# Relation 0 by plain products instead of block products, with the list work and the low parts moved to fit

**Profile.** The page is one execution under the profiler, slowest core; times in us unless marked ns, Lnnn a source line. Parts: engine busy times, 40 slices in busy tenths (PEclk is TensorE's granted clock), DMA queues, the critical chain, the costliest instruction groups (busy, mean ns, idle before and its releaser), DMA issues.

```text
span 1570.8 us, 19747 instructions
## 1 busy us (share of the span) xinstructions
PE 1484.0 (94%) x6838; PEld 1206.6 (77%) x6838; DVE 1090.0 (69%) x1613; ACT 492.4 (31%) x748; POOL 818.7 (52%) x692
## 2 busy tenths in 40 slices
PE   6879999989899988997999999999999989999998
PEld 6857777767676765886888888888888777888997
DVE  5676856557767738613879898786676774798986
ACT  5642332242343332332222222222222113334331
POOL 5551276756576651578645455445566644243230
PEclk9989999999999999998999999999999999999999
DMA  6598847748666674766877787777899885542111
GB/s 218 203 340 271 284 131 237 256 143 268 209 219 204 221 251 138 254 242 216 289 239 265 247 274 260 260 258 235 281 363 330 301 297 189 189 168 74 41 41 51
DMA packets 166660, 351.68 MB, mean 224 GB/s; under 512 B 28585, under 2 KB 42144, under 8 KB 166552
## 3 DMA queue, kind: packets, MB, share of 16 engines
q1 hardware_dynamic: 94760, 198.49, 37.3%
q0 software_dynamic: 33056, 83.02, 16.9%
q10 hardware_dynamic: 38736, 68.83, 11.8%
HBM read 269.35 MB, written 93.17 MB: 231 GB/s over the span
## 4 chain that ended last, share of the span: by engine, by line
PE 59%; DVE 15%; issue 9%; DMA 7%; POOL 6%; ACT 3%; ACTq 0%; SPq 0%; POOLq 0%; DVEq 0%
PE ps L2447 26%; PE ps L2470 16%; PE ps L2714 3%; DMA u_sum<-u_rows 3%; PE ps L2765 2%; PE ps L2598 2%; POOL weight_list L1308 2%; PE ps L2723 2%; POOL WL L1241 1%; PE ps L2554 1%; DVE prefix L2103 1%; PE ps L2805 1%; PE ps L2590 1%; DMA edge_words<-in_edge_type 1%; POOL source_rows L1315 1%
## 5 line engine op out<-in xcount | busy, mean ns | idle before, releaser
L2447 PE MATMUL ps<-WH,XTH 128*128 128x512 f32 (+1 forms) x880 | 342.1, 389 | 4.7 <-DVE XTL L1500 4.6
L2447 PE MATMUL ps<-WL,XTH 128*128 128x512 f32 (+1 forms) x880 | 340.1, 387 | 0.0
L2447 PE MATMUL ps<-WH,XTL 128*128 128x512 f32 (+1 forms) x880 | 340.0, 386 | 0.0
L1315 POOL DMA_INDIRECT source_rows<-relation_rows,row_list x180 | 221.0, 1228 | 212.1 <-DVE u_sum L2154 113.8
L2470 PE MATMUL ps<-WH,XTH 128*128 128x512 f32 x700 | 285.8, 408 | 17.4 <-ACT ps L2985 9.2
L2470 PE MATMUL ps<-WH,XTL 128*128 128x512 f32 x700 | 276.6, 395 | 0.0
L2470 PE MATMUL ps<-WL,XTH 128*128 128x512 f32 x700 | 276.6, 395 | 0.0
L1336 POOL DMA_INDIRECT edge_lists<-edge_words x160 | 198.9, 1243 | 56.5 <-issue 42.3
L2447 PEld LDWEIGHTS ps<-WH,XTH 128*128 128x128 f32 x880 | 166.8, 190 | 39.7 <-DVE XTL L1500 6.9
L2447 PEld LDWEIGHTS ps<-WL,XTH 128*128 128x128 f32 x880 | 166.7, 189 | 32.1
L2447 PEld LDWEIGHTS ps<-WH,XTL 128*128 128x128 f32 x880 | 166.4, 189 | 31.8
(11 more groups left out here) (397 smaller groups left out, 2274.7 us busy)
## 6 DMA issues: line engine op xcount, KB each, us to landing
relation_rows<-product_rows ACTq DMA_DIRECT2D x160, 256.0 KB, 4.3
RAW<-in_L_gnn_weight SPq DMA_DIRECT2D x128, 256.0 KB, 5.3
XTH<-x_sums SPq DMA_DIRECT2D x100, 256.0 KB, 3.7
XTL<-x_sums SPq DMA_DIRECT2D x100, 256.0 KB, 4.9
weight_sums<-in_L_gnn_weight SPq DMA_DIRECT2D x40, 256.0 KB, 4.9
weight_differences<-in_L_gnn_weight SPq DMA_DIRECT2D x40, 256.0 KB, 5.7
u_rows<-u_sum SPq DMA_DIRECT2D x20, 512.0 KB, 6.0
RAW<-in_L_gnn_w_gate SPq DMA_DIRECT2D x32, 256.0 KB, 4.8
```

The lines of the kernel that those rows point to most:

```text
L1315: return g.indirect_dma_start(out=XG[:, slot, :].bitcast(F32), out_offset=None, in_=y_d[group], in_offset=bass.IndirectOffsetOnAxis(ap=row ...
L2447: mm = t_.matmul(ps[:, bank, 0:w], a[:, t, k, :], b, start=(k == 0 and j == 0), stop=(k == KT - 1 and j == 2))
```

**Starting point.**

| What | Value |
| --- | --- |
| time, median of three (lowest, highest) | 1575.03 us (1568.33, 1579.21) |
| time of the profiled execution | 1572.56 us |
| span of the profile | 1570.8 us |
| mean granted TensorE clock | 0.984 |
| TensorE busy | 1484.0 us (94%) |
| VectorE busy | 1090.0 us (69%) |
| GpSimd busy | 818.7 us (52%) |
| ScalarE busy | 492.4 us (31%) |
| TensorE's share of the chain that ended last | 59% |

**Computes.**

```python
xn = _layernorm(x, axis=-1)
...
out = x @ root + bias
for r in range(weight.shape[0]):          # 8 relations
    mask = (edge_type == r).astype(x.dtype)
    sums = jax.ops.segment_sum(msgs * mask[:, None], dst, num_segments=n)
    cnt = jax.ops.segment_sum(mask, dst, num_segments=n)
    mean = sums / jnp.maximum(cnt, 1.0)[:, None]
    out = out + mean @ weight[r]
```

**Patch.** Relation 0 becomes 20 plain products, in steps 10 to 29, and block products are kept for relations 1 to 4 (140 units in steps 30 to 99). The sums of x are built in steps 10 to 18, from the tiles themselves and no longer from kept copies, in one pair of buffers; the streamed tiles come back at steps 25 to 30. The edges are loaded at the start; VectorE numbers them behind the last of the sums of x, with no unit's work in between. VectorE makes all low parts of the block weights from their second run up to step 78 (before: every other one), GpSimd makes those of relation 0. GpSimd scatters four columns a step from step 26 on, not three from step 27.

```diff
+WHOLE = 1
+SREL = GROUPS[0][1] - WHOLE
...
+H_UNITS = H_REL + 2 * WHOLE
+U0 = NT * H_UNITS
 E0 = NT * HALF0
-PH2 = NT + (UNITS + 1) // 2
+PH2 = U0 + UNITS // 2
...
-RUN_ENDS_AT = ((18, 3), (19, 3), (20, 7), (21, 7))
-SCATTER_FROM, SCATTER_EACH = 27, 3
+RUN_ENDS_AT = ((19, 3), (20, 3), (22, 3), (23, 3))
+SCATTER_FROM, SCATTER_EACH = 26, 4
...
-    at = NT + j * PAIRS // 2
-    return j > 0 and (k % 2 == 1 or at >= COUNTED_AT)
+    at = U0 + j * PAIRS // 2
+    return j > 0 and (k % 2 == 1 or at < LISTS_AT - 2 or at >= COUNTED_AT)
...
-SUMS_OUT_AT = (-1, 1, 2, 4, 6)
-SUMS_HI_AT = (8, 9, 11, 12, 13)
+SUMS_HI_AT = (12, 13, 15, 16, 18)
+SUMS_OUT_AT = SUMS_HI_AT
+FIRST_PIECES = (21, 25)
+FIRST_AT = (10, 11, 13, 14, 16)
+FIRST_ROWS = 24
...
+            load_edges()
             load_edge_ends()
...
             def store_sums_x(p):
...
+                sp.wait_ge(sx_hi, p + 1 + after_xth)
+                sp.dma_start(sx_d[p, 0], SXH[:].bitcast(I32)).then_inc(sx_out[p % 2], 16)
+                sp.wait_ge(sx_summed, 6 * p + 6 + after_ln)
+                sp.dma_start(sx_d[p, 1], sx_tile(p).bitcast(I32)).then_inc(sx_out[p % 2], 16)
...
             def sums_hi(p):
...
+                act.wait_ge(sx_summed, 6 * p + 5 + after_ln)
+                if p == 0:
+                    act.wait_ge(w_low, KT)
+                else:
+                    act.wait_ge(sx_out[(p - 1) % 2], 32 * ((p + 1) // 2) + after_first)
+                a.activation(SXH[:], sx_tile(p), ACT.Copy).then_inc(sx_hi, 1)
...
-            next_unit()
-            sums_x(2)
-            sums_lo(2)
...
-            dve.wait_ge(sx_out[0], 192 + after_first)
-            dve.wait_ge(sx_out[1], 128 + after_first)
+            for p in range(PAIRS):
+                sums_x(p)
+                sums_lo(p)
             edge_words()
             edge_places()
             bucket_totals()
...
-            for n in range(NT):
+            for n in range(U0):
                 product(n, beside)
             for w in range(UNITS):
-                unit(w, beside, NT + w // 2, HK * (w % 2))
+                unit(w, beside, U0 + w // 2, HK * (w % 2))
```

More of the change, by code:

```diff
@@ L78 @@
 HK = KT // 2
-SREL = GROUPS[0][1]
+WHOLE = 1
+SREL = GROUPS[0][1] - WHOLE
 ORDER = (1, 2, 6, 7, 4, 5, 3)
@@ L180, in pair_unit @@
 def pair_unit(n, k):
-    return 2 * (n - NT) + k // HK
+    return 2 * (n - U0) + k // HK
 def unit_of(w):
@@ L190, in t_row @@
 def t_row(j, k):
-    return KT + HK * j + k
+    return KT * H_UNITS + HK * j + k
 def std_row(q):
-    return KT + HK * NRUN + q - KT * HALF0
+    return q if q < KT * H_UNITS else KT * H_UNITS + HK * NRUN + q - KT * HALF0
 def run_of(r, i):
     return RUNS.index((r, i))
-BLOCKS_TO = [NT + sum(i in BLOCK_OF for _, i in RUNS[:j]) * PAIRS for j in range(NRUN + 1)]
+BLOCKS_TO = [U0 + sum(i in BLOCK_OF for _, i in RUNS[:j]) * PAIRS for j in range(NRUN + 1)]
 def block_of(w):
@@ L226, in low_on_dve @@
 def low_on_dve(j, k):
-    at = NT + j * PAIRS // 2
-    return j > 0 and (k % 2 == 1 or at >= COUNTED_AT)
+    at = U0 + j * PAIRS // 2
+    return j > 0 and (k % 2 == 1 or at < LISTS_AT - 2 or at >= COUNTED_AT)
 def low_table():
     table, counts = [], [0, 0]
-    for x in range(KT + HK * NRUN + KT * (NH + 2 - HALF0)):
-        j, k = divmod(x - KT, HK)
-        on_dve = x < KT or (j < NRUN and low_on_dve(j, k)) or             (std_row(KT * HALF0) <= x < std_row(KT * (HALF0 + 1)) and k % 2 == 1)
+    for x in range(KT * H_UNITS + HK * NRUN + KT * (NH + 2 - HALF0)):
+        j, k = divmod(x - KT * H_UNITS, HK)
+        on_dve = x < KT or (0 <= j < NRUN and low_on_dve(j, k)) or             (std_row(KT * HALF0) <= x < std_row(KT * (HALF0 + 1)) and k % 2 == 1)
         counts[on_dve] += 1
@@ L259, in block_at @@
 def block_at(n):
-    return n if n < NT else n + SKIP
+    return n if n < U0 else n + SKIP
 def prods_to(e):
-    return e + 1 if e < NT else NT + UNITS + e - E0 + 1
+    return e + 1 if e < U0 else U0 + UNITS + e - E0 + 1
 PRODS = prods_to(NE - 1)
@@ L467, in gps_layer @@
         combined, after_xtl = xtl_ready, NT
-        sx_second, after_rstd = ln_rstd, 2 * len(LN_TILES)
+        sx_joined, after_rstd = ln_rstd, 2 * len(LN_TILES)
         sx_summed, after_ln = dve_ln, NT
-        sx_hi, after_xth = xth_ready, NT + PAIRS
+        sx_hi, after_xth = xth_ready, NT
         sx_out, after_first = (gam_in, x_in[5]), 16
@@ L627, in first_hi @@
         def first_hi(q):
-            return WH[:, 1, HK + q, 0:3 * HID] if q < HK else WH[:, 0, q, 0:3 * HID]
+            return WH[:, 0, q, 0:3 * HID]
         def first_lo(q):
-            return WL[:, 1, HK + q, 0:3 * HID] if q < HK else WL[:, 0, q, 0:3 * HID]
+            return WL[:, 0, q, 0:3 * HID]
         def ring_slot(x):
@@ L646, in t_hi @@
         def t_hi(j, k):
-            return WH[:, 0, k, :] if j % 2 == 0 else WH[:, 1, HK + k, :]
+            return WH[:, 0, k, :] if j % 2 == 1 else WH[:, 1, HK + k, :]
         def t_lo(j, k):
-            return WL[:, 0, k, :] if j % 2 == 0 else WL[:, 1, HK + k, :]
+            return WL[:, 0, k, :] if j % 2 == 1 else WL[:, 1, HK + k, :]
         def t_source(j, k):
@@ L669, in x_place, with sx_tile, sums_out, ring_base @@
             return {1: (p, 0), 2: (p, HK), 4: (PAIRS + p, HK)}.get(i, (PAIRS + p, 0))
[L671 to L698, removed]
+        def sx_tile(p):
+            at = 2 + 2 * (p % 2)
+            return XS[:, at:at + 2, :].rearrange("p a (b c) -> p (a b) c", b=2)
+        def sums_out(eng):
+            eng.wait_ge(sx_out[0], 96 + after_first)
+            eng.wait_ge(sx_out[1], 64 + after_first)
         def std_count(q):
+            if q < KT * H_UNITS:
+                return 32 + 16 * ((q - KT) // RAWS + 1)
             s = q % RAWS
-            return 32 + 16 * (len(RING_ROWS) // RINGS) + 16 * len(range(KT * HALF0 + (s - KT * HALF0) % RAWS,
-                                                                        q + 1, RAWS))
+            return ring_base(s) + 16 * (len(RING_ROWS) // RINGS) + 16 * len(
+                range(KT * HALF0 + (s - KT * HALF0) % RAWS, q + 1, RAWS))
+        def ring_base(s):
+            return 32 + (16 * sum(q % RAWS == s for q in range(KT, KT * H_UNITS)) if s < RAWS else 0)
         def prod_bank(e):
@@ L709, in unit_bank @@
         def unit_bank(u):
-            return 4 + (u + (u >= NT + UNITS)) % 4
+            return 4 + u % 4
         def unit_free(eng, u):
-            if u < NT or u >= NT + UNITS:
-                eng.wait_ge(ev, u + 1 if u < NT else u - NT - UNITS + E0 + 1)
+            if u < U0 or u >= U0 + UNITS:
+                eng.wait_ge(ev, u + 1 if u < U0 else u - U0 - UNITS + E0 + 1)
                 return
-            r, i, p = unit_of(u - NT)
+            r, i, p = unit_of(u - U0)
             if i == 1:
@@ L720, in unit_free @@
             elif i in (6, 7):
-                eng.wait_ge(v_added, sums_to(u - NT) + after_stats)
+                eng.wait_ge(v_added, sums_to(u - U0) + after_stats)
             else:
-                eng.wait_ge(ev, block_of(u - NT) + 1)
+                eng.wait_ge(ev, block_of(u - U0) + 1)
         def ev_slot(s):
@@ L882, in load_raw @@
                 h, k = q // KT, q % KT
+                if KT <= q < KT * H_UNITS:
+                    low_done(sp, max(q, KT + RAWS) - RAWS if q >= KT + RAWS else RAWS - 1)
                 if h >= HALF0:
@@ L916, in load_piece @@
                 sp_rows = slice((HK * back + k) * P, (HK * back + k + 1) * P)
-                return sp.dma_start(to, weight[r][sp_rows, HW * side:HW * side + HW])
+                return sp.dma_start(to, weight[WHOLE + r][sp_rows, HW * side:HW * side + HW])
             def load_t(j, k):
@@ L937, in load_t @@
                 if x < RINGS:
-                    low_done(sp, RAWS - 1)
+                    low_done(sp, KT * H_UNITS - 1)
                 else:
@@ L960, in load_slot @@
                 if x >= PAIRS:
-                    sp.wait_ge(prod, NT + STREAM_UNITS[x - PAIRS] + 1)
+                    sp.wait_ge(prod, U0 + STREAM_UNITS[x - PAIRS] + 1)
                 else:
-                    sp.wait_ge(prod, t + 1)
+                    sp.wait_ge(prod, U0 - NT + t + 1)
                     sp.wait_ge(ax_out, 32 * PAIRS + after_raw)
-                    sp.wait_ge(sx_out[p % 2], 64 * (p // 2 + 1) + after_first)
+                    sp.wait_ge(sx_out[p % 2], 32 * (p // 2 + 1) + after_first)
                 for half, to in enumerate((XTH, XTL)):
@@ L979, in store_sums_x @@
             def store_sums_x(p):
[L981 to L990, removed]
+                sp.wait_ge(sx_hi, p + 1 + after_xth)
+                sp.dma_start(sx_d[p, 0], SXH[:].bitcast(I32)).then_inc(sx_out[p % 2], 16)
+                sp.wait_ge(sx_summed, 6 * p + 6 + after_ln)
+                sp.dma_start(sx_d[p, 1], sx_tile(p).bitcast(I32)).then_inc(sx_out[p % 2], 16)
+            load_raw(KT)
             load_x(6)
-            load_t(0, 1)
-            load_t(0, 2)
+            load_raw(KT + 1)
```

(151 more changed lines are left out.)

85 lines of the change are left out of this document (17 added, 68 removed).

**After the run.** Change in run time: +0.43%.

The changed kernel takes 1578.46 us (median of 19 runs, 1573.73 to 1584.61) against 1571.45 us (median of 19 runs, 1563.99 to 1579.21) for the kernel before: a ratio of 1.0043, 95% interval [1.0031, 1.0056]. It is 7 us slower. The profiled execution has a span of 1575.9 us, 5.1 us more than the span before, so the two traces show most of the difference and it can be laid out by stage.

A forecast was written before the change was run, and what follows sets the result against it. The prediction took TensorE to bound the kernel and summed 13.6 - 19.6 - 5 + 5 = -6 us, thus 1569 us from 1575 us, range 1552 to 1587 us.

The forecast's parts named there:

- The matmuls added: Relation 0 on TensorE: plain products need 60 matmuls more (480 for 420) at 0.227 us each, adding 13.6 us.
- The hole at the start of the blocks recovered: TensorE between 75 and 125 us: the slow start of the block products goes away, all 19.6 us lost there recovered.
- The new wait: TensorE at step 19, for run ends numbered behind five one-buffer rounds of sums of x: 5 us of stall added.
- The lists: TensorE idle 6.8 us from 575 to 625 us, where lists are read: earlier scatters shorten it, 5 us gained.
- The strongest way to the other side: TensorE stands about 20 us at step 19, its clock falls, the list gain fails: 1593 us; chance of slower 0.13.

**Why the prediction was wrong.**

The main cause: in the changed kernel TensorE stands 24.0 us at step 19 for the run ends of the edges, which VectorE numbers only behind five rounds of sums of x. With the edges numbered ahead of the sums and the stores of the sums issued ahead of the weight loads, and nothing left out, that wait was gone (another of 4.0 us showed) and the kernel took 1556.72 us, 0.9897 [0.9864, 0.9929] of the kernel before, while the changed kernel takes 1.0043 [1.0031, 1.0056] of it. The prediction was 1569 us, 6 us less than the 1575 us it started from; measured were 7 us more than the 1571.45 us of the kernel before.

- **The matmuls added** (13.6 us, 60 matmuls at the steady pace): the pace held, 112 plain matmuls in 25 us from 75 us on and 442 in 100 us later.
- **The hole at the start of the blocks recovered** (19.6 us): it went, as forecast. At the steady 0.227 us the 480 plain matmuls of relation 0 are 109.0 us by working out, and relation 0 took 117.9 us before, with 420. Relation 0 in the changed kernel takes 142.4 us: the 109.0 us, the wait of 24.0 us, and 9.4 us, of which by estimate about 2 us are half clock behind the wait and 3.3 us are 24 small matmuls of the key features, which ran in the blocks of relations 1 to 4 before. Some 4 us are left unsplit.
- **The new wait** (5 us): this is the step that failed. The prediction named it, with its mechanism (five rounds of the sums of x through one buffer for the high part, and the edges numbered behind the last), and mis-sized it by a factor of five: it measured 24.0 us. The prediction took a round as 10 us; the rounds took 12.3 to 13.9 us, and the fifth ended at 135.9 us. The landing time of a store, which it went by, was not what failed: the stores of 1024 KB landed after 3.9 and 5.4 us once they were issued ahead of the weight loads, against its 4.7 to 5.9 us for stores of 512 KB. It overlooked that SyncE issues in order: the store of the first round stood 3.9 us behind a weight load that waits for GpSimd, the second store went out 0.5 us behind it, and it landed after 7.2 us. It also overlooked that VectorE's sums take longer while GpSimd works. With the stores moved ahead of the loads alone, rounds of 9.4 and 9.6 us alternated with rounds of 14.5 and 12.4 us, the wait fell from 24.0 to 16.4 us, and the kernel took 0.9973 [0.9951, 0.9995] of the time before.
- **The two ends of that wait** were never worked out. From the first copy of the high part (78.2 us) it was 63.6 us to the run ends (141.8 us), and 39.7 us to the place where TensorE asks for them (117.9 us). Even with rounds of 10 us the fifth would have ended at about 122 us and the run ends been there at about 128 us, by estimate from the same trace: a wait of some 10 us, so the 5 us do not follow from the prediction's own rounds. The first copy waits in ScalarE's order behind a product of TensorE, so what TensorE gains ahead of it moves both ends. What TensorE gains behind it, as by the recovered hole, makes it ask earlier and stand longer; part of that gain was thus given back.
- **The lists** (5 us): right in direction and about right in size. GpSimd's last scatter starts at 456.9 us, and at 579.0 us before. With the list part undone (the low parts and the pace of the scatters together) the blocks of relations 1 to 4 took 482.2 us against 476.1 us, and TensorE stood 7.3 us at the lists again (5.4 us and 1.9 us).
- **Left out**: the stage ahead of relation 0 became 6.7 us shorter (72.7 to 66.0 us). The waits of TensorE there for low parts of x on VectorE fell from 4.6 to 0.5 us; VectorE now reads those tiles from PSUM and not from a kept copy that ScalarE had to make first. No run isolates this. Of the 14.2 us that the blocks of relations 1 to 4 gained, 6 us are the list part, and 3.3 us are no gain but the 24 small matmuls of the key features that moved into relation 0 (eight of them took 1.11 us in the kernel before). The other 5 us are not explained by a run.

The strongest way to the other side had the wait right: it named about 20 us at step 19 with a fall of the clock. Its 1593 us came out too high because the gain at the lists did not fail and two other stages gained as well. Those two gains, which no term of the sum holds, also paid for part of the mis-sized wait; that the sum missed the change by 13 us and not by 19 or more is luck.

**What to carry to other kernels.**

When a change fills a hole on the engine that bounds the kernel, work out both ends of the next wait: when the engine now asks, and when the other side is ready. The engine arrives earlier by what was gained since the other side's start, so a chain that nobody waited for before can take the gain back. A chain with a round trip to DRAM is not sized by the landing time of its stores alone: look at what stands ahead of them in the issuing queue, and at what runs beside the chain's own operations. Work that is independent of the chain, as the edge numbers were, is best put ahead of it, into time in which its engine stands; here VectorE stood 12.2 us ahead of its first subtraction.

**What the hardware showed that was not expected.**

VectorE's operations on two operands in SBUF and GpSimd's operations hold each other up. With the stores first and a second buffer for the high part, one of VectorE on 512 columns took 2.77 us beside an operation of GpSimd on 1024 columns and 0.69 us without one, and that of GpSimd took 3.37 us and not 2.40. VectorE had no stores to wait for in that run, and its second round still took 14.5 us from one copy of the high part to the next (88.46 to 102.99 us); the first and the third, in which GpSimd did nothing beside the operations on 512 columns, took 9.4 us. This fits the second buffer buying nothing, though no run took GpSimd's work away. The Trainium skill, "SBUF — State Buffer", section "Who interferes with whom", says that a VectorE instruction with two SBUF inputs contends with a GpSimd instruction that reads SBUF. The same section of the Trainium skill calls the ports that the two share an exclusive lock and says that the order of issue decides who blocks. The trace agrees: each of the three long operations of VectorE in the second round ended 0.55 to 0.56 us after one of GpSimd had ended.
